# Graph layers on one core: splitting of the row maxima on GpSimd, the last rows in two halves, new engine orders, and every score pair of the maxima copied by ScalarE

### Which function is being tuned?

```python
def attention_layer(x, adj, W, a, slope):            # layers 0, 2, 3
    Wh = x @ W
    e = leaky_relu((Wh @ a[:64])[:, None] + (Wh @ a[64:])[None, :], slope)
    att = softmax(where(adj > 0, e, -big), axis=1)
    return elu(att @ Wh)

def taylor_layer(h, adj, w_k, w_q):                  # layer 1
    h = h - mean(h); h = h / max(norm(h), 1e-12)
    a = softmax((h @ w_k) @ (h @ w_q).T / sqrt(8), axis=-1)
    a = adj * a
    a = a / a.sum(axis=-1, keepdims=True)
    result = a; a2 = a @ a; result += a2 / 2
    a4 = a2 @ a2; result += a4 / 6
    return result @ h

x = layernorm(x + attention_layer(x, adj, W0, a0, 0.2))
x = layernorm(x + taylor_layer(x, adj, w_k, w_q))
x = layernorm(x + attention_layer(x, adj, W2, a2, 0.2))
x = layernorm(x + attention_layer(x, adj, W3, a3, 0.01))
```

### Which lines change?

- Of the maxima, all 32 pairs are copied by ScalarE; VectorE reads none from PSUM. The banks hold all maxima before the first pair of exponentials (`MIXED = 0`).
- The split of a group's maxima in three parts (5 small operations) is done by GpSimd; VectorE keeps the two operations ahead of it (`lower_max_dve`). The three shifts of each later layer and the addition of epsilon ahead of the power in the norms of layers 1 to 3 go to GpSimd too.
- The last group of the last layer is worked in two halves of two tiles (rows, exponential, residual, norm, store).
- The lengths of the rows in the first norm use one operation fewer in a chain, and the halves of the turned input are loaded by the other queue each.
- The orders of all engines are new, of which only some are shown here; of the ten warm-up matmuls ahead of the first units four stay, and two of four are left in the round before.

```diff
-        def norm_pool(pool, layer, g):
-
-            i = norm_at(layer, g)
+        def norm_pool(pool, layer, g, half=None):
+
+            i, b, qs = norm_at(layer, g, half), norm_at(layer, g) % 2, within(half)
+            pool.wait_ge(mv_ready, i + 1)
+            pool.tensor_scalar(v[:, b, 0, qs], mv[:, b, qs, 1], LN_EPS, None, ALU.add).then_inc(v_ready, 1)
             pool.wait_ge(v_ready, i + 1)
...
+            pool.wait_ge(bound_ready, 1)
+            for al in range(1, NL):
+                shifts(pool, al)
+
+        def max_parts_pool(pool, g):
+
+            rows = tiles(g)
+            pool.wait_ge(mx_up, g + 1)
+            for a in range(3):
+                if a:
+                    pool.wait_ge(m_step, 5 * g + 2 * a)
+                pool.tensor_copy(k_stack[:, rows, STACK + a], mx[:, a, rows]).then_inc(m_step, 1)
+                if a < 2:
+                    pool.wait_ge(m_step, 5 * g + 2 * a + 1)
+                    pool.tensor_tensor(mx[:, a + 1, rows], mx[:, a, rows], k_stack[:, rows, STACK + a],
+                                       ALU.subtract).then_inc(m_step, 1)
 
...
+            max_parts_pool(pool, 0)
+            max_parts_pool(pool, 1)
+            max_parts_pool(pool, 2)
+            max_parts_pool(pool, 3)
...
-            norm_pool(pool, 3, 3)
+            norm_pool(pool, 3, 3, 0)
+            norm_pool(pool, 3, 3, 1)
...
-        MIXED = 4
+        MIXED = 0
         IN_BANKS = ([("max", n) for n in range(2 * NT - MIXED)]
                     + [use for n in range(MIXED) for use in (("pair", n), ("max", 2 * NT - MIXED + n))]
                     + [("pair", n) for n in range(MIXED, 2 * NT)])
...
         def copied_by_act(n):
-            return n % 8 != 7
+            return not (False)
...
+            max_act(act, 11)
             keys_act(act, 3)
-            for n in range(10, 15):
+            for n in range(12, 16):
                 max_act(act, n)
             stack_act(act, 3)
-            for n in range(16, 23):
+            for n in range(16, 27):
                 max_act(act, n)
-            max_act(act, 24)
-            max_act(act, 25)
             turned_max_act(act, 0)
-            max_act(act, 26)
-            max_act(act, 27)
+            for n in range(27, 32):
+                max_act(act, n)
+            turned_max_act(act, 1)
             exp_pair_act(act, 0)
-            max_act(act, 28)
+            turned_max_act(act, 2)
...
-        def max_parts_dve(dve, g):
+        def lower_max_dve(dve, g):
...
                                      in1=mx[:, 1, rows], op0=ALU.mult, op1=ALU.min).then_inc(mx_up, 1)
-            dve.wait_ge(mx_up, g + 1)
-            for a in range(3):
-                if a:
-                    dve.wait_ge(m_step, 5 * g + 2 * a)
-                dve.tensor_copy(k_stack[:, rows, STACK + a], mx[:, a, rows]).then_inc(m_step, 1)
-                if a < 2:
-                    dve.wait_ge(m_step, 5 * g + 2 * a + 1)
-                    dve.tensor_tensor(mx[:, a + 1, rows], mx[:, a, rows], k_stack[:, rows, STACK + a],
-                                      ALU.subtract).then_inc(m_step, 1)
...
-        def rows_dve(dve, al, g):
-
-            k = al * NG + g
-            b = k % 2
-            low, high = sums[:, g % 2, :, 0, :], sums[:, g % 2, :, 1, :]
-            dve.wait_ge(pair_read, 2 * (k + 1))
+        def rows_dve(dve, al, g, half=None):
+
+            k, qs, rows = al * NG + g, within(half), rows_of(g, half)
+            n, b = k + (half or 0) + 1, k % 2
+            shape = [PART, many(half), FV]
+            low, high = sums[:, g % 2, qs, 0, :], sums[:, g % 2, qs, 1, :]
+            dve.wait_ge(pair_read, 2 * k + (2 if half is None else half + 1))
             dve.wait_ge(c0_ready, k + 1)
-            dve.scalar_tensor_tensor(out=low, in0=c0[:, al, tiles(g)].unsqueeze(2).to_broadcast([PART, GT, FV]),
+            dve.scalar_tensor_tensor(out=low, in0=c0[:, al, rows].unsqueeze(2).to_broadcast(shape),
                                      scalar=HIGHEST, in1=low, op0=ALU.min, op1=ALU.mult).then_inc(raised_ready, 1)
-            dve.wait_ge(raised_ready, k + 1)
+            dve.wait_ge(raised_ready, n)
             dve.tensor_tensor(high, low, high, ALU.add).then_inc(total_ready, 1)
-            dve.wait_ge(total_ready, k + 1)
-            dve.reciprocal(rinv[:, tiles(g)], high[:, :, F]).then_inc(rinv_ready, 1)
-            dve.wait_ge(rinv_ready, k + 1)
-            dve.tensor_tensor(h[:, b], high[:, :, 0:F], rinv[:, tiles(g)].unsqueeze(2).to_broadcast([PART, GT, F]),
+            dve.wait_ge(total_ready, n)
+            dve.reciprocal(rinv[:, rows], high[:, :, F]).then_inc(rinv_ready, 1)
+            dve.wait_ge(rinv_ready, n)
+            dve.tensor_tensor(h[:, b, qs], high[:, :, 0:F], rinv[:, rows].unsqueeze(2).to_broadcast([PART, many(half), F]),
                               ALU.mult).then_inc(h_ready, 1)
...
+            layer_norm_dve(dve, 3, 2, 2)
             pair_dve(dve, 2, 6)
-            layer_norm_dve(dve, 3, 2, 2)
+            rows_dve(dve, 2, 3, 0)
             layer_norm_dve(dve, 3, 2, 3)
+            residual_dve(dve, 2, 3, 0, 0)
+            residual_dve(dve, 2, 3, 1, 0)
+            statistics_dve(dve, 3, 3, 0)
+            layer_norm_dve(dve, 3, 3, 2, 0)
             pair_dve(dve, 2, 7)
-            rows_dve(dve, 2, 3)
-            residual_dve(dve, 2, 3, 0)
-            residual_dve(dve, 2, 3, 1)
-            statistics_dve(dve, 3, 3)
-            layer_norm_dve(dve, 3, 3, 2)
-            layer_norm_dve(dve, 3, 3, 3)
+            layer_norm_dve(dve, 3, 3, 3, 0)
+            rows_dve(dve, 2, 3, 1)
+            residual_dve(dve, 2, 3, 0, 1)
...
             join_max_dve(dve, 1)
+            lower_max_dve(dve, 0)
             max_dve(dve, 22)
-            max_parts_dve(dve, 0)
+            turned_max_dve(dve, 1)
             max_dve(dve, 23)
-            turned_max_dve(dve, 1)
+            lower_max_dve(dve, 1)
+            max_dve(dve, 25)
             join_max_dve(dve, 2)
-            max_dve(dve, 25)
-            max_parts_dve(dve, 1)
             max_dve(dve, 26)
             max_dve(dve, 27)
+            turned_max_dve(dve, 2)
+            max_dve(dve, 28)
+            lower_max_dve(dve, 2)
+            for n in range(29, 32):
+                max_dve(dve, n)
+            join_max_dve(dve, 3)
             part_pair_dve(dve, 0)
+            turned_max_dve(dve, 3)
...
             wa_pe(pe)
-            warm_pe(pe, 4, 3)
...
+            stay_warm_pe(pe, 4)
+            unit_pe(pe, 0, (1,), 0)
             later_wa_pe(pe)
+            unit_pe(pe, 0, (2, 0), 0)
             wnorm_pe(pe)
-            stay_warm_pe(pe, 10)
-            for jp in range(0, 2):
+            unit_pe(pe, 0, (1, 0), 1)
...
+            for n in range(17, 24):
                 max_pe(pe, n)
             turn_max_pe(pe, 0)
             max_pe(pe, 24)
             max_pe(pe, 25)
             turn_max_pe(pe, 1)
-            turn_max_stack_pe(pe, 0)
             max_pe(pe, 26)
             max_pe(pe, 27)
-            pair_scores_pe(pe, 0)
+            turn_max_stack_pe(pe, 0)
             max_pe(pe, 28)
-            pair_scores_pe(pe, 1)
             max_pe(pe, 29)
-            pair_scores_pe(pe, 2)
             turn_max_pe(pe, 2)
             turn_max_stack_pe(pe, 1)
             max_pe(pe, 30)
-            pair_scores_pe(pe, 3)
             max_pe(pe, 31)
-            pair_scores_pe(pe, 4)
-            first_product_pe(pe, 0)
-            pair_scores_pe(pe, 5)
+            pair_scores_pe(pe, 0)
+            pair_scores_pe(pe, 1)
             turn_max_stack_pe(pe, 2)
             turn_max_pe(pe, 3)
+            pair_scores_pe(pe, 2)
+            pair_scores_pe(pe, 3)
+            first_product_pe(pe, 0)
+            pair_scores_pe(pe, 4)
+            turn_max_stack_pe(pe, 3)
+            pair_scores_pe(pe, 5)
...
```

More of the change, by code:

```diff
@@ L289, in graph_layers, with norm_at, rows_of, within @@
         res_ready = sem("res_ready")
-        def norm_at(layer, g):
-            return layer * NG + g
+        def norm_at(layer, g, half=None):
+            return layer * NG + g + (half or 0)
+        def rows_of(g, half=None):
+            return tiles(g) if half is None else slice(g * GT + 2 * half, g * GT + 2 * half + 2)
+        def within(half=None):
+            return slice(0, GT) if half is None else slice(2 * half, 2 * half + 2)
+        def many(half=None):
+            return GT if half is None else 2
         def turn_at(al, g):
@@ L333, in _, with shifts @@
             sp.dma_start(x[:, :, :], x_in.rearrange("p (t f) -> p t f", f=F)).then_inc(x_loaded, 16)
[L334 to L338, removed]
+            for g, half in ((0, None), (1, None), (2, None), (3, 0), (3, 1)):
+                rows = rows_of(g, half)
+                sp.wait_ge(x_ready, norm_at(3, g, half) + 1)
+                sp.dma_start(out[:, rows.start * F:rows.stop * F],
+                             x[:, rows, :].rearrange("p t f -> p (t f)")).then_inc(stored, 16)
```

(222 more changed lines are left out.)

575 lines of the change are left out of this document (228 added, 347 removed).

### What does the profiler show before the change?

The page is one execution under the profiler, slowest core; times in us unless marked ns, Lnnn a source line. Parts: engine busy times, 40 slices in busy tenths (PEclk is TensorE's granted clock), DMA queues, the critical chain, the costliest instruction groups (busy, mean ns, idle before and its releaser), DMA issues.

```text
span 372.2 us, 9737 instructions
## 1 busy us (share of the span) xinstructions
PE 344.3 (93%) x4070; PEld 298.8 (80%) x4070; DVE 286.2 (77%) x692; ACT 220.7 (59%) x257; POOL 81.9 (22%) x84
## 2 busy tenths in 40 slices
PE   8597989988979999999999999999999998999990
PEld 5477979944435677779999999999899998999990
DVE  1798789899889999998356223357989999989885
ACT  2999995377869898883000000016989629799300
POOL 8403547214000000000000000122104652115521
PEclk9989999999989999999999999999999999999998
DMA  8999900000000000000000000000000000000000
GB/s 142 105 148 107 106 7 2 3 0 0 2 1 2 2 0 3 2 2 2 3 4 2 2 4 2 2 2 4 0 3 2 2 2 1 3 2 2 16 21 23
DMA packets 5691, 6.81 MB, mean 18 GB/s; under 512 B 400, under 2 KB 5136, under 8 KB 5648
## 3 DMA queue, kind: packets, MB, share of 16 engines
q0 software_dynamic: 4352, 4.20, 12.2%
q1 hardware_dynamic: 1152, 1.73, 1.4%
q10 hardware_dynamic: 144, 0.26, 0.2%
HBM read 18.24 MB, written 0.52 MB: 50 GB/s over the span
## 4 chain that ended last, share of the span: by engine, by line
PE 45%; issue 15%; DVE 12%; ACT 10%; DMA 10%; POOL 7%; POOLq 0%; ACTq 0%; DVEq 0%
PE psum L1811 17%; PE psum L1589 11%; DMA adj<-adj_t 10%; ACT prob L512 7%; PE psum L1787 6%; PE psum L1819 5%; PE psum L1820 5%; POOL adj L425 3%; POOL rstd L389 2%; DVE prob L973 2%; ACT prob L600 1%; DVE prob L918 1%; POOL prob L405 1%; DVE prob L1083 1%; DVE prob L921 1%
## 5 line engine op out<-in xcount | busy, mean ns | idle before, releaser
L1589 PE MATMUL psum<-prob 128*128 128x195 bf16 x1536 | 140.9, 249 | 5.6 <-DVE prob L1083 2.5
L1589 PEld LDWEIGHTS psum<-prob 128*128 128x128 fp8e4 x1536 | 134.7, 96 | 9.0 <-DVE prob L1083 3.5
L512 ACT ACTIVATE prob<-r_row,sd 128x1024 int8<-128x1024 f32 x96 | 101.3, 1136 | 1.3 <-DVE sd L1044 1.1
L1811 PE MATMUL psum<-val,prob 128*128 128x128 f16 x1536 | 87.4, 218 | 0.1
L1811 PEld LDWEIGHTS psum<-val,prob 128*128 128x128 f16 x1536 | 86.6, 97 | 0.4 <-ACT xT L612 0.3
L389 POOL TENSOR_TENSOR rstd<-v,powers 128x4 f32<-128x4 f32 x12 | 14.2, 1185 | 198.1 <-DVE v L823 198.0
L464 ACT ACTIVATE xT<-psum 128x256 f32<-128x256 f32 x12 | 4.6, 380 | 80.8 <-PE psum L1492 80.7
L1819 PE MATMUL psum<-adj,hide 128*128 128x512 fp8e4 x128 | 49.6, 387 | 2.7 <-DVE prob L921 1.2
L1820 PE MATMUL psum<-r_row 75*128 75x512 bf16 (+1 forms) x128 | 49.6, 387 | 0.0
L1065 DVE TENSOR_TENSOR prob<-prob,adj 128x512 int32<-128x512 int32 x48 | 39.6, 833 | 9.5 <-ACT prob L512 7.7
L405 POOL TENSOR_TENSOR prob<-adj,prob 128x512 int32<-128x512 int32 x24 | 33.2, 1388 | 59.7 <-DVE prob L1065 59.7
(11 more groups left out here) (123 smaller groups left out, 364.3 us busy)
## 6 DMA issues: line engine op xcount, KB each, us to landing
adj<-adj_t POOLq DMA_DIRECT2D x16, 256.0 KB, 22.2
x<-x_rows SPq DMA_DIRECT2D x1, 512.0 KB, 7.0
out_rows<-x SPq DMA_DIRECT2D x4, 128.0 KB, 1.8
wts<-weights SPq DMA_DIRECT2D x1, 278.0 KB, 4.3
xT<-x_turned ACTq DMA_DIRECT2D x1, 256.0 KB, 3.5
xT<-x_turned SPq DMA_DIRECT2D x1, 256.0 KB, 3.6
wts<-weights SPq DMA_DIRECT2D x1, 131.0 KB, 3.2
```

Of the source, the lines that this page charges most:

```text
L512: act.activation(signs[:, gs, jt, :], r_row[:, gs, :], ACT.Sign, bias=sd[:, al, jt, 1:2]).then_inc(signs_ready, 1)
L1589: last = pe.matmul(pair_sums(n)[:, t, m, :], mask[m][:, g, jt, i * PART:(i + 1) * PART], upper[al][:, jt, m].rearrange("p k f -> p (k f)") ...
L1811: last = pe.matmul(product_sums(k, q), prob16[:, g, jt, a, q * PART:(q + 1) * PART], val16[:, (n + 1) % 2, jt, 0:HALF], start=(q == 0 and ...
```

### How long did it take before?

| | us |
|---|---|
| median of 3 runs (372.54 to 375.87) | 372.78 |
| profiled execution, its own time | 373.98 |
| its span | 372.2 |
| TensorE busy in the span | 344.3 |
| VectorE busy | 286.2 |
| ScalarE busy | 220.7 |
| GpSimd busy | 81.9 |

### What was expected?

VectorE and ScalarE were taken to bound the maxima, TensorE and VectorE the exponentials, transfers and ScalarE the start, matmuls the stretches between. About 5.5 minus 2.5, plus 1.5, plus 0.8 gave 5.3 us, so 367.5 us, range 360 to 376.

### Did it help?

The kernel now needs 1.6% less time.

The kernel after takes 367.09 us, the median of 4 runs (366.85 to 367.67), beside 372.66 us, the median of 4 runs, for the kernel before on the same chip: a ratio of 0.984 with a 95% interval of 0.980 to 0.988. Its profiled execution took 366.85 us, with a span of 365.0 us. The profiled execution of before, 373.98 us with a span of 372.2 us, lies 1.3 us above the median of its runs, so the two traces differ by 7.2 us where the medians differ by 5.6.

What follows compares the result with a forecast made beforehand.

Steps and rivals of the forecast that it cites:

- its sum: Whole kernel: about 5.5 minus 2.5, plus 1.5, plus 0.8, that is 5.3 us sooner, so 367.5 us.
- The maxima: Stretch from 72 to 119 us: expected to end 5 to 6 us sooner.
- VectorE's relief: In the maxima: 2.1 us off VectorE by copying four pairs on ScalarE, 3.5 us more by moving twenty small splits.
- the limit moves to ScalarE: In the maxima: VectorE left with about 36 us of work, ScalarE with about 42, so the limiting engine changes.
- The exponentials: After the maxima: two to three us come back, since pairs once mixed between the last maxima run afterwards.
- only the first group's split would be needed at once: In the exponentials: GpSimd's splits are slower than VectorE's, but only the first group's parts are wanted immediately; no size given.
- The first layer: Up to 48 us: fewer warm-up matmuls and earlier units leave less TensorE work behind, about 1.5 us.
- The stretches between "do not change": Matmul-bound stretches between the exponentials and the tail: claimed to keep their time.
- The tail: At the end: five row operations on half the rows save about 1 us, partly eaten by GpSimd's addition; 0.8 in total.

### Why the time fell by 5.6 us, and which steps of the sum were wrong

The prediction was 367.5 us, and 367.09 us was measured (372.66 us before), but the terms of its sum were not the measured ones.

**The main cause.** The gain comes from the pair of two parts: all score pairs of the maxima copied by one engine, and engine orders laid out for that. With the split of the maxima on VectorE throughout, four kernels show it: old orders with four pairs read from PSUM by VectorE, ratio 1; old orders with all pairs copied by ScalarE, 1.005 (1.001 to 1.008); new orders with the four PSUM reads, 1.005 (1.001 to 1.009); new orders with all pairs copied, 0.982 (0.978 to 0.986). Each part alone gains nothing (half a per cent slower, with intervals just above 1), and both together gain almost two per cent. The traces place this between the end of the first layer and the end of the first product, which runs along with the exponentials: in the new orders this stretch took 106.25 us with the PSUM reads and 96.3 us with the copies, in the old orders 99.95 and 100.1 us. (The new orders here include those of all layers, the halves of the last rows, and the shifts and additions moved to GpSimd.) The new orders also bring the end of the first layer forward, by 3.7 us in the kernel after and still by 3.35 us where the four PSUM reads and VectorE's split were put back; there this lead was lost again in the maxima.

**Why the parts need each other.** TensorE writes the scores into three pairs of banks in turn, and a pair is free again when its one reader has come to it in that reader's own order. In the new orders with the four PSUM reads put back, TensorE stood 1.83 and 2.03 us for folds that take 1.22 us, because VectorE did other work first. After both waits, and after one of 2.64 us for GpSimd's split, the granted clock fell: four stretches of 8 us ran at 0.77 to 0.80 of the full clock, which leaves out 6.8 us of it. In the old orders with the copies alone, a copy came ahead of a stack step that TensorE needed, and TensorE stood 2.06 us, in place of 1.15 us before. In the kernel after, TensorE's waits for readers of the score banks in this stage were 0.6 us and less (the waits for GpSimd's split were 0.89 and 1.57 us), and the clock was 1.00 from 56 us on to the exponentials' end. That the lost clock follows from the wait is read from the traces, not tried by itself.

**The maxima: mechanism half right, size wrong.** The prediction had VectorE's relief (2.1 us of folds and 3.5 us of splits) end the maxima 5 to 6 us sooner. The last copy ended 11.2 us sooner, at 103.9 us in place of 115.1, and the last read of a maximum from the banks 13.5 us sooner, since VectorE's last fold from PSUM had ended at 117.4 us. It was right that the limit moves to ScalarE: its idle time ahead of the copies went from 5.5 to 0.0 us. The step that failed is taking the gain from VectorE's busy time: in the old orders the copies alone gave a ratio of 1.005, and the copies with the split on GpSimd, which is the whole relief, 1.021 (383.4 us); in the new orders, putting the split back on VectorE left the time the same within the intervals (368.07 us, ratio 0.982, against 0.984). An estimated 3.3 of the 11.2 us are three exponentials of 1.1 us that ScalarE ran ahead of its last copy before and now runs behind it.

**The exponentials: right by one count only.** Two to three us were expected to come back once no exponentials are mixed in between the last maxima. The lead over the kernel before fell from 11.2 us at the last copy to 8.45 us at the end of the first product, by 2.75 us; counted from that last read, 13.5 us, it fell by 5.0 us. And the prediction said that only the first group's split would be needed at once, and that was wrong: the two waits in the kernel after were for the third and the fourth group's parts, 0.89 and 1.57 us.

**The first layer: too small.** Expected were 1.5 us; the last units of the layer ended 3.7 us sooner. From 23.7 us on TensorE ran units without a wait of note up to 70.7 us, where it had stood 1.8 us at about 50 us before. Which of the new orders or the fewer warm-up matmuls did this was not tried.

**The stretches between "do not change": wrong.** It holds for the products, where the lead stayed 8.45 us, but in the last two layers the kernel after gives 2.4 us back. With the old orders and the undivided last group put there, the time from the end of the fourth product to the last matmul was 102.5 us as before, in place of 104.9. In the kernel after TensorE waits there more often for VectorE's piece sums and for GpSimd's masks; the rows (total, times, longest), first of the kernel before, which has none for GpSimd's masks:

```profile
PE psum L1589 <- DVE prob L1083: 0.7, 2, 0.4
```

```profile
PE psum L1614 <- DVE prob L1097: 2.2, 5, 0.6
PE psum L1614 <- POOL prob L441: 1.0, 2, 0.7
```

All waits that are listed there add up to 3.4 us before and 4.9 us after, so they show about 1.5 of the 2.4 us.

**The tail: close.** Expected were 0.8 us; the time from the last matmul to the end fell from 8.7 to 7.6 us, and the row operations from 0.43 to 0.29 us each, not to half.

So the sum came out by errors that cancel: by the end of the exponentials it was 4 us too small (4.5 expected, 8.45 measured), and it left out the 2.4 us lost behind it. The tail gave 0.4 us more than expected. The rest is the traces' own difference of 7.2 us beside 5.6 us in the medians. Open is which of the reordered steps in the first layer and the maxima matter most.

### What carries over to other kernels?

Where one engine fills a few buffers and several others empty them, count when each reader's own order comes to a buffer, not how busy the readers are: a reader that is less busy but comes late costs the writer the wait, and here also clock. A change of who reads and a change of the order belong together, and each should be judged with the other; tried alone, both looked like losses. Order by stage what a change brings, since a gain made early can be partly lost in a stage that nobody meant to change.

### What did the runs show of the hardware?

**The clock.** Some short stops of TensorE were followed by a stretch at the lower level, and others were not. In the kernel after with the four PSUM reads put back, TensorE stood 1.83 us up to 82.82 us. This window came behind it, at 0.51 of 2.4 GHz, which is the 1.2 GHz level, with matmuls of 512 columns 0.43 us apart in place of 0.22:

```profile
84.30:91.00 6.70, 6.70 (x20) 3.00 (x19) 3.45 (x14) 4.26 (x6) 0.30 (x1) 0.51 0.00 0
```

In the kernel before, a stop of about the same length left the clock at 1.00:

```profile
50.87 6.51 PE L1589 MATMUL psum<-prob 128*128 128x195 bf16 x72 [1.79 <-DVE prob L1083]
```

```profile
52.00:56.00 4.00, 4.00 (x49) 4.00 (x47) 3.55 (x19) 4.00 (x4) 1.57 (x2) 1.00 0.00 0
```

So the length of a stop alone does not tell here whether the clock falls; what else decides was not tried. The kernel after ran at the lower level at its start, where TensorE stood 5.86 us; the row of the first units and the window behind it:

```profile
18.13 1.47 PE L1614 MATMUL psum<-prob 128*128 128x195 bf16 x8 [5.86 <-DVE prob L450]
```

```profile
18.00:24.00 6.00, 5.87 (x32) 4.90 (x33) 4.39 (x14) 6.00 (x7) 0.00 (x0) 0.50 1.11 170
```

The Trainium skill, "TensorE: Matmul & The Clock Gate", Part 1, names two states of the array's clock, 1.2 GHz for an idle array and 2.4 GHz for a busy one. The traces agree on the two levels: the clock was 0.50 and 0.51 in the two slow stretches, behind stops of 5.86 and 1.83 us, and 1.00 in the other.

**GpSimd's small operations.** The same kind of 128x4 operation took from 0.20 us to over 1 us. Here are GpSimd's last steps of the fourth group's split in the kernel after, then VectorE at the same time:

```profile
109.21 0.20 POOL L429 CAST k_stack<-mx 128x4 bf16<-128x4 f32 x1
109.49 1.13 POOL L432 TENSOR_TENSOR mx<-mx,k_stack 128x4 f32<-128x4 f32 x1
110.68 1.07 POOL L429 CAST k_stack<-mx 128x4 bf16<-128x4 f32 x1
```

```profile
109.33 1.23 DVE L993 TENSOR_TENSOR prob<-xT,prob 128x1024 f16<-128x1024 f32 x1 [0.25 <-ACT prob L661]
110.48 1.22 DVE L993 TENSOR_TENSOR prob<-sumsT,prob 128x1024 f16<-128x1024 f32 x1
```

Both long steps begin while a VectorE operation with two SBUF inputs runs and end within 0.1 us of its end. TensorE waited 1.57 us for the last of them. The Trainium skill, "SBUF — State Buffer", "SBUF: two separate sides", says that VectorE and GpSimd share a pair of ports under an exclusive lock, held for a whole instruction, and that a VectorE operation with two SBUF inputs takes it against a GpSimd operation that reads SBUF. The trace agrees, with 1.13 and 1.07 us in place of 0.20.
